# A quantized product feeding a 3-bit feed-forward layer: loads moved to GpSimd, and another order at the passage between the two products

### Which function is being tuned?

```python
def _layernorm(x): ...            # over the last axis, eps 1e-5, no gain

def fake_quant(x, s, z):
    q = jnp.clip(jnp.round(x / s + z), 0.0, 255.0)
    return (q - z) * s

def reference(x, ctx, s1, z1, s2, z2, weight_q3, weight_norm, bias):
    # x: (2, 1024, 2048) f32, ctx: (2, 2048, 2048) f32
    x = x + jnp.matmul(fake_quant(_layernorm(x), s1, z1), fake_quant(ctx, s2, z2))
    # 3-bit codes, 8 of them in 3 bytes, one norm n for each 32 codes
    w = ((unpack_3bit(weight_q3) / 7.0) * (2.0 * n) - n).reshape(2048, 2048)
    return x + jnp.einsum('bsi,oi->bso', _layernorm(x), w) + bias
```

### What does the change do?

GpSimd issues the later loads of `x` and `ctx`, in one program with the add of the first four row tiles; that add now goes by pieces of 512 columns, with `x` in two half-row buffers. The loads of the first batch's rows (`load_y0`) and of the second chunk's weights (`load_weights(1)`) stand earlier in SyncE's program. In sections 6 and 7 the split of row tile 0 (`y_high(0, 0)`) stands behind the rounding of the last piece of `ctx`, and VectorE's splits stand one place later and between other tiles. In sections 1 and 2 TensorE transposes the second tile of `x` behind the third product rather than the second, and from section 3 on the column term is spread behind the first product.

```diff
 # SyncE
-                        sp.wait_ge(stored[n], 16 * RT)
+                        sp.wait_ge(stored[n], 16 * (RT - 1))
...
-                    if i % 2 == 1 and h in (2 * NC, 2 * NC + 1):
-                        load_y0(2 * (h - 2 * NC) + i // 2)
-                    if i == 0 and h == H1 - 2:
+                    if i % 2 == 1 and 2 * NC - 1 <= h <= 2 * NC + 1 and 0 <= 2 * (h - 2 * NC) + i // 2 + 1 < I:
+                        load_y0(2 * (h - 2 * NC) + i // 2 + 1)
+                    if i == I - 1 and h == H1 - 3:
                         load_weights(1)
 # GpSimd
+            def load_ctx(v):
+                b, c, q, slot = v // 16, v // 4 % NC, v % 4, 2 + v % 2
+                pool.wait_ge(ctx_rounded, v - 1)
+                ...
+            def load_x(pair, a):
+                m, slot = 2 * pair + a, 2 * (pair % 2) + a
+                pool.wait_ge(x_rounded, m - 3)
+                ...
-            for i in range(I):
-                if i == 0:
-                    pool.wait_ge(u1T_done, 2 * NT)
-                pool.dma_start(x_row, x_rows[i * P:(i + 1) * P, :]).then_inc(x0_loaded, 16)
-                pool.wait_ge(y0_loaded[i], 16)
-                pool.wait_ge(x0_loaded, 16 * (i + 1))
-                pool.tensor_tensor(y0_in[:, i], y0_in[:, i], x_row, ALU.add).then_inc(x_added, 1)
-                pool.wait_ge(x_added, i + 1)
-                save_x1(i, y0_in[:, i])
+            def load_half(q):
+                i, a = q // 2, q % 2
+                if q >= 2:
+                    pool.wait_ge(x_added, 2 * (q - 1))
+                pool.dma_start(x_half[:, a], x_rows[i * P:(i + 1) * P, a * D // 2:(a + 1) * D // 2]).then_inc(half_loaded[a], 16)
+            def add_first(i):
+                pool.wait_ge(y0_loaded[i], 16)
+                for c in range(NC):
+                    a, k = c // 2, c % 2
+                    pool.wait_ge(half_loaded[a], 16 * (i + 1))
+                    part = y0_in[:, i, c * N:(c + 1) * N]
+                    pool.tensor_tensor(part, part, x_half[:, a, k * N:(k + 1) * N], ALU.add).then_inc(x_added, 1)
+                    if k == 1 and i + 1 < I:
+                        load_half(2 * i + a + 2)
+                pool.wait_ge(x_added, NC * (i + 1))
+                save_x1(i, y0_in[:, i])
+            load_x(4, 0)
+            load_x(4, 1)
+            load_ctx(6)
+            load_x(5, 0)
+            load_x(5, 1)
+            for v in (7, 8, 9):
+                load_ctx(v)
+            load_x(6, 0)
+            load_x(6, 1)
+            for h in range(2, H1 - 3):
+                for a in range(2):
+                    load_ctx(2 * (h + 3) + a)
+                    if h + 5 < RT:
+                        load_x(h + 5, a)
+                if h == 4:
+                    ...                       # the all-reduce of the largest norm
+                if h == 6:
+                    pool.wait_ge(u1T_done, 2 * NT)
+                    load_half(0)
+                    load_half(1)
+                if 8 <= h < 8 + I:
+                    add_first(h - 8)
 # ScalarE: its waits and issues of these loads are gone, and
-                    ctx_step(0)
+                    round_ctx(h + 2, 0)
...
                         transposed_x(h + 2, 1, 1)
+                    round_ctx(h + 2, 1)
                     if s == B * NC - 2 and j == 1:
                         y_high(0, 0)
-                    ctx_step(1)
 # VectorE
                         take_ctx(h + 2, 1, s + 1, j * 2 + 1)
-                        if s == B * NC - 2 and j == 1:
-                            take_y(0, 0)
                         finish_x1(h, 2, s)
...
-                        for i in range(I):
-                            if (j, i) == (0, 0):
-                                take_y(0, 1)
-                            finish_x1(h, i, s)
-                            if (j, i) == (0, 1):
-                                weights_in(1)
-                            if (j, i) == (0, 3):
-                                take_y(0, 2)
+                        if j == 0:
+                            take_y(0, 0)
+                            finish_x1(h, 0, s)
+                            finish_x1(h, 1, s)
+                            take_y(0, 1)
+                            finish_x1(h, 2, s)
+                            weights_in(1)
+                            finish_x1(h, 3, s)
+                        else:
+                            finish_x1(h, 0, s)
+                            finish_x1(h, 1, s)
+                            take_y(0, 2)
+                            finish_x1(h, 2, s)
+                            finish_x1(h, 3, s)
 # TensorE
-                if (j, i) == (0, 1):
+                if (j, i) == (0, 1 if s < WPREP else 0):
                     spread_columns(s)
...
-                        if s in (1, 2) and i < 2:
-                            transpose_x(h + 2, i)
+                        if s in (1, 2) and i % 2 == 0:
+                            transpose_x(h + 2, i // 2)
```

More of the change, by code:

```diff
@@ L104, in build @@
         bias_0 = wtmp[:, 0:N]
-        x_row = rows[:, :].rearrange("p a n -> p (a n)").bitcast(fp32)
+        x_half = rows[:, :].bitcast(fp32)
         x_piece = [scratch[:, 4 * N:5 * N], norms_2[:, :].rearrange("p o n -> p (o n)")]
@@ L160, in build @@
         x_loaded = [sem(f"x_loaded{j}") for j in range(4)]
+        ctx_more = [sem(f"ctx_more{j}") for j in range(2)]
+        x_more = [sem(f"x_more{j}") for j in range(4)]
         resid_loaded = [sem(f"resid_loaded{i}") for i in range(I)]
@@ L182, in build @@
         spread_ready = sem("spread_ready")
-        x0_loaded = sem("x0_loaded")
+        half_loaded = [sem(f"half_loaded{j}") for j in range(2)]
         piece_loaded = [sem(f"piece_loaded{j}") for j in range(2)]
@@ L355, in _ @@
                                    pattern=[[-1, P]], channel_multiplier=1).then_inc(const_set, 1)
-            pool.wait_ge(amax_ready, 1)
-            pool.partition_all_reduce(gmax, amax, P, bass.bass_isa.ReduceOp.max).then_inc(gmax_ready, 1)
+            def load_ctx(v):
+                b, c, q, slot = v // 16, v // 4 % NC, v % 4, 2 + v % 2
+                pool.wait_ge(ctx_rounded, v - 1)
+                src = ctx[b, q * 4 * P:(q + 1) * 4 * P, c * N:(c + 1) * N]
+                pool.dma_start(ctx_in[:, slot].rearrange("p (t n) -> p t n", t=4),
+                               src.rearrange("(t p) n -> p t n", p=P)).then_inc(ctx_more[v % 2], 16)
@@ L359, in save_x1 @@
+            def load_x(pair, a):
+                m, slot = 2 * pair + a, 2 * (pair % 2) + a
+                pool.wait_ge(x_rounded, m - 3)
+                pool.dma_start(x_in[:, slot], x_rows[m * P:(m + 1) * P, :]).then_inc(x_more[slot], 16)
             def save_x1(y, src):
                 pool.dma_start(x1_rows[y * P:(y + 1) * P, :], src).then_inc(x1_saved[y % I], 16)
-            for i in range(I):
-                if i == 0:
-                    pool.wait_ge(u1T_done, 2 * NT)
-                pool.dma_start(x_row, x_rows[i * P:(i + 1) * P, :]).then_inc(x0_loaded, 16)
-                pool.wait_ge(y0_loaded[i], 16)
-                pool.wait_ge(x0_loaded, 16 * (i + 1))
-                pool.tensor_tensor(y0_in[:, i], y0_in[:, i], x_row, ALU.add).then_inc(x_added, 1)
-                pool.wait_ge(x_added, i + 1)
-                save_x1(i, y0_in[:, i])
+            def load_half(q):
[3 more added lines that the diff above has]
+                pool.dma_start(x_half[:, a], x_rows[i * P:(i + 1) * P, a * D // 2:(a + 1) * D // 2]).then_inc(half_loaded[a], 16)
@@ new lines, in _ @@
+            load_x(4, 0)
[13 more added lines that the diff above has]
+                if h == 4:
+                    pool.wait_ge(amax_ready, 1)
+                    pool.partition_all_reduce(gmax, amax, P, bass.bass_isa.ReduceOp.max).then_inc(gmax_ready, 1)
+                if h == 6:
+                    pool.wait_ge(u1T_done, 2 * NT)
+                    load_half(0)
+                    load_half(1)
+                if 8 <= h < 8 + I:
+                    add_first(h - 8)
@@ L374, in load_piece @@
                 if q >= 2:
-                    pool.wait_ge(x_added, I + q - 1)
+                    pool.wait_ge(x_added, I * NC + q - 1)
                 pool.dma_start(x_piece[q % 2], x_rows[y * P:(y + 1) * P, c * N:(c + 1) * N]).then_inc(piece_loaded[q % 2], 16)
@@ L390, in _ @@
                         load_piece(q + 2)
-                pool.wait_ge(x_added, I + (y - I + 1) * NC)
+                pool.wait_ge(x_added, (y + 1) * NC)
                 save_x1(y, y_row)
@@ L396, in _ @@
         def _(act):
[L397 to L408, removed]
             def round_ctx(vp, a):
                 v = vp * 2 + a
-                if isinstance(vp, int) and vp < 2:
-                    slot = (v + 2) % 4
-                    act.wait_ge(ctx_loaded[slot], 16)
-                else:
-                    slot = 2 + a
-                    act.wait_ge(ctx_loaded[slot], vp * 16)
```

(53 more changed lines are left out.)

### Where does the old version spend its time?

How to read it: one execution, slowest core, us unless ns; L and a number is a source line. 1 busy time by engine, 2 the same in 40 slices (tenths; PEclk the granted TensorE clock), 3 DMA queues, 4 the chain that set the end, 5 groups by cost and what they waited for, 6 DMA issues and landing times.

```text
span 990.6 us, 11783 instructions
## 1 busy us (share of the span) xinstructions
PE 936.6 (95%) x4856; PEld 435.8 (44%) x4856; DVE 515.7 (52%) x938; ACT 246.4 (25%) x166; POOL 123.1 (12%) x130
## 2 busy tenths in 40 slices
PE   0798999999886999999999999999999999999998
PEld 0354454444333444444444444444444444444443
DVE  5778845548664989673753515435153351531111
ACT  4787674433442222221111001011010110100000
POOL 0000000033200000005222331130311302000000
PEclk9999999999987999999999999999999999999999
DMA  8898867699647631135877846464454654423210
GB/s 316 299 318 302 293 203 237 216 397 367 219 90 146 172 103 42 44 89 209 229 210 187 224 169 159 133 191 112 168 147 140 167 142 146 106 50 77 64 42 32
DMA packets 129112, 172.27 MB, mean 174 GB/s; under 512 B 76080, under 2 KB 78128, under 8 KB 122288
## 3 DMA queue, kind: packets, MB, share of 16 engines
q1 hardware_dynamic: 41136, 85.74, 27.6%
q10 hardware_dynamic: 81216, 52.43, 20.2%
q0 software_dynamic: 6720, 33.56, 9.4%
HBM read 104.60 MB, written 50.33 MB: 156 GB/s over the span
## 4 chain that ended last, share of the span: by engine, by line
PE 74%; DMA 8%; DVE 7%; issue 5%; ACT 4%; POOL 2%; SPq 0%; ACTq 0%; DVEq 0%; POOLq 0%
PE acc L1083 21%; PE acc L1084 21%; PE acc L1082 21%; PE acc L1049 9%; DMA rows<-in_x 3%; POOL W L368 2%; DVE bn_x L636 1%; ACT full L420 1%; ACT full L428 1%; DMA scratch<-in_L_ffn_weight_norm 1%; DMA W<-x_scratch 1%; DMA yT<-in_ctx 1%; DMA W<-in_x 1%; DMA scratch<-in_L_ffn_bias 1%; DVE W L776 1%
## 5 line engine op out<-in xcount | busy, mean ns | idle before, releaser
L1082 PE MATMUL acc<-W,yT 128*128 128x512 f16 x1024 | 388.1, 379 | 0.0
L1083 PE MATMUL acc<-W,yT 128*128 128x512 f16 x1024 | 388.1, 379 | 0.0
L1084 PE MATMUL acc<-W,yT 128*128 128x512 f16 x1024 | 388.1, 379 | 0.0
L1049 PE MATMUL acc<-W 128*128 128x512 f16 x1024 | 233.7, 386 | 1.4 <-DVE resid L690 1.3
L954 DVE SCALAR_TENSOR_TENSOR resid<-acc,drv,resid 128x512 f32<-128x512 f32 x64 | 48.1, 751 | 306.7 <-PE acc L1084 305.9
L1049 PEld LDWEIGHTS acc<-W 128*128 128x128 f16 x1024 | 99.4, 99 | 123.3 <-issue 10.7
L1084 PEld LDWEIGHTS acc<-W,yT 128*128 128x128 f16 x1024 | 100.2, 98 | 120.8
L1082 PEld LDWEIGHTS acc<-W,yT 128*128 128x128 f16 x1024 | 100.2, 98 | 120.6
L1083 PEld LDWEIGHTS acc<-W,yT 128*128 128x128 f16 x1024 | 100.2, 98 | 120.6
L420 ACT ACTIVATE full<-yT,par,drv 128x2048 int16<-128x2048 f32 x32 | 66.8, 2088 | 16.6 <-DMA yT<-in_ctx 14.7
L488 ACT ACTIVATE rows<-full,small 128x2048 f16<-128x2048 f32 x6 | 23.2, 3865 | 188.9 <-DMA yT<-rows 139.4
(11 more groups left out here) (131 smaller groups left out, 583.0 us busy)
## 6 DMA issues: line engine op xcount, KB each, us to landing
yT<-in_ctx ACTq DMA_DIRECT2D x26, 1024.0 KB, 7.6
x_scratch<-resid SPq DMA_DIRECT2D x64, 256.0 KB, 5.3
resid<-x_scratch SPq DMA_DIRECT2D x64, 256.0 KB, 4.0
out<-resid SPq DMA_DIRECT2D x64, 256.0 KB, 2.5
W<-in_x SPq DMA_DIRECT2D x8, 1024.0 KB, 9.4
W<-in_x ACTq DMA_DIRECT2D x8, 1024.0 KB, 7.5
yT<-in_ctx SPq DMA_DIRECT2D x6, 1024.0 KB, 13.4
full<-x_scratch SPq DMA_DIRECT2D x6, 1024.0 KB, 7.4
```

What stands on the lines that cost most here:

```text
L1049: last = nc.tensor.matmul(acc[i][:, :], u1T_rows(s // NC, r, None)[:, t * P:(t + 1) * P], u2[:, s % 2, t, :], start=(t == 0), stop=(t == T ...
L1082: nc.tensor.matmul(acc[bank][:, :], yh, wh, start=(t == 0), stop=False)
L1083: nc.tensor.matmul(acc[bank][:, :], yh, wl, start=False, stop=False)
L1084: last = nc.tensor.matmul(acc[bank][:, :], yl, wh, start=False, stop=(t == T - 1))
```

### What were the times without the change?

| | before |
|---|---|
| measured time, median of 3 | 995.01 us |
| profiled execution, its own time | 992.53 us |
| its span in the trace | 990.6 us |
| PE (TensorE matmul) busy | 936.6 us, 95% |
| DVE (VectorE) busy | 515.7 us, 52% |
| ACT (ScalarE) busy | 246.4 us, 25% |
| POOL (GpSimd) busy | 123.1 us, 12% |
| DMA | 172.27 MB, mean 174 GB/s |
| q10, q0 (loads issued by ScalarE and GpSimd among others) | 52.43 MB, 33.56 MB |
| chain that ended last | PE 74%, DMA 8%, DVE 7%, issue 5%, ACT 4%, POOL 2% |

### What happened to the run time?

Run time went down by 1.5%.

The changed kernel took 979.42 us (median of 4 runs, 976.29 to 984.26) against 994.37 us before: a ratio of 0.985, 95% interval 0.981 to 0.990, some 15 us less. The first product ended 13.9 us earlier (306.18 us against 320.05 us of the span); the second took 670.4 us in place of 670.5.

What follows compares the result with a forecast made beforehand. TensorE was taken to bound the kernel from about 90 us on; 19 us at the passage plus 4 from transposes less 4 of losses gave about 18 to 19 us: 976.5 us, 8 in 10 between 968 and 989.

Steps and rivals of the forecast that it cites:

- three waits of TensorE at the passage go: Sections 6 and 7: waits for the last ctx piece (5.3 us), norms (7.1) and a finished tile (1.3) go, 13.7 us.
- the clock gives 5 to 6 us more: Last two stretches before the second product: without gaps TensorE's clock, 0.90 and 0.74 before, holds, saving another 5 to 6 us.
- the waits add up one by one: At the passage: the three waits' 13.7 us and the clock's 5 to 6 us were summed to 19 us.
- the later transposes of x save 4 us and cost 2 to 3: Sections 1 and 2: two of five waits for ScalarE go, about 4 us; later ctx and weights' transposes cost 2 to 3.
- 1 us lost to slower loads by GpSimd: Early sections, without spare time: GpSimd's loads may land later than ScalarE's (14.60 against 8.11 us), 1 us of loss.
- counter-case: Ctx loads behind GpSimd's waits and adds make four to six section starts 4 to 6 us late: about 1000 us; slower, 0.09.
- work off the path: GpSimd's adds of the first rows: they end earlier and are off the path; no cost booked for them.

### Why was the prediction right, and which of its terms were not?

**The main cause.** The kernel became faster because of the new order at the passage between the two products, and most of it because the second chunk's weights are loaded one step earlier. With the whole new order and none of the moved loads the ratio was 0.985 (0.981 to 0.989), the same as the full change's 0.985; with the loads and adds moved and the passage as before it was 1.002. That one line, the earlier load of the weights, gave 0.989 (0.987 to 0.992), about 11 us, by itself. In the kernel before, the load was issued at 294.69 us, landed after 9.3 us, VectorE stood still 9.6 us for it and TensorE 7.1 us. Issued a step earlier, and in front of the splits' DMA transposes rather than behind them, it landed in 3.9 us (with the line alone) or 3.5 us (in the full change), and lay ready when VectorE came to it.

**Forecast: three waits of TensorE at the passage go (for the last piece of ctx, for the second chunk's norms, for a finished tile), 13.7 us, and the clock gives 5 to 6 us more; 19 us.** Right in sum: from the start of section 6 to the second product the kernel took 61.95 us in place of 80.21, 18.3 us less, and the granted clock of TensorE in the last 45 us before the second product was 1.00, where it had been 0.90 and 0.74. The clock's part shows in single rows: behind the 7.1 us wait a group of 8 transposes had taken 1.06 us, without it 0.61 us.

**Wrong in that sum: that the waits add up one by one.** With only ScalarE's rounding put first, the 5.3 us wait at section 7 fell to 0.5 us (in part because TensorE itself came late in that execution), and the time did not change (1.001, 0.999 to 1.003): a wait of 5.9 us for the column term stood there in its place, because VectorE makes that term behind the split, and the split waits for the high half that ScalarE now makes later. VectorE's last clip came 3.1 us sooner, its column term not at all (29.1 us behind the fourth row tile's statistics in both). So the rounding can pay only if the splits move too, which no run shows by itself: what all the rest of the order gives beyond the weights' load is the difference of 0.989 and 0.985, some 4 us, which is within the two intervals and still has the later transposes of x in it.

**Forecast: the later transposes of x save 4 us and cost 2 to 3.** Right, though the 7.9 us in five waits that it put into sections 1 and 2 are those of the whole first product: two of the five lie there, 1.78 us each, and each has another 0.22 us behind it. These are gone, and 0.9 us at the end of section 1, 1.6 us and 0.4 us ahead of the first weights' transposes came in their place. From section 1 to section 5 four kernels with the later transposes took 131.2 to 131.4 us, three without them 132.5 to 134.7 (a fifth with them waited 2.3 us at the start of section 1, ran on at a lower clock and took 134.6).

**Forecast: 1 us lost to slower loads by GpSimd.** The loss was elsewhere and larger. The loads landed in 7.9 us, by ScalarE in 7.6. But section 5 grew by 7.0 us, most of it two new waits of TensorE (5.2 us at the start of section 6, 1.5 us for section 5's column term), and the clock behind the longer one (0.87) cost some 2 us more: the opening of section 6, up to the products of its second tile, took 7.1 us (244.23 to 251.30) against 4.7 us for that of section 7. The forecast saw GpSimd's adds as a reason for loads to come late, priced only in its counter-case; it took the adds themselves for work off the path. The step that failed is this one: while an add runs on GpSimd, some of VectorE's instructions are held up. VectorE's clip of ctx took 5.12 us in place of 0.75, from just behind the start of GpSimd's adds (4.91 us) to just behind their end, and TensorE waited 5.2 us for it. An instruction that takes a finished tile out of `acc` was not held up (0.75 us under an add of 4.52 us in the kernel before). It was no accident of one run: the rounding that releases the clip also releases GpSimd's next load, and the add follows that load at once; with the loads moved and the passage as before the clip took 5.13 us under adds of 4.92 us.

The rivals, late loads and DMA traffic, fell with one run: with the adds cut to one column in 512, all loads and waits kept, the clip took 0.74 us, the wait was gone, section 5 took its old 28.92 us and the kernel 971.85 us (0.975). So the adds cost this kernel about 10 us (0.985 less 0.975, each with 0.004 either way), where the change as a whole gained 15; the traces have 9.4 us of it between the start of section 5 and the second product (97.9 against 88.5 us). Without the adds the passage itself took 59.5 us, 20.7 less than before. To start the add only behind the clip did not win this back (0.987, 0.983 to 0.991): the four VectorE instructions that follow then took 6.2 us in place of 2.5, the column term behind them came late, and TensorE waited 5.1 us for that.

The Trainium skill has this on its page "SBUF — State Buffer", in the section "Who interferes with whom": VectorE's second pair of SBUF ports is shared with GpSimd under an exclusive lock, and "the second one to issue fully blocks until the first finishes" (from the summary of the same page). It says so of VectorE instructions in its two-port modes, and of those with two SBUF inputs beside a GpSimd instruction that reads SBUF; that the clip runs in such a mode, no run here shows. The 5.12 us against 0.75 us agree with a block, but the clip was held through four adds and not only to the end of the first.

That 979.4 us lies only 3 us above the forecast 976.5 us is partly luck. Over the first product the passage gave 18.3 us where 19 were forecast, all that stands ahead of section 5 gave 2.6 us where the forecast's gains and losses came to about nothing, and section 5 lost 7.0 us that the forecast did not have: 13.9 us in all, not 18 to 19. The 2.6 us are within the spread between executions: in four traces of kernels that differ up to there in GpSimd's adds at most, section 5 began between 208.3 and 213.4 us.

What remains open is what the moved loads do by themselves. With the loads and adds moved and the passage as before nothing was gained (1.002, 1.000 to 1.004), and the whole new order without them has the same time as the full change (0.985 both). In its trace the order alone was quicker from section 5 to the second product, 93.0 against 97.9 us, though whole-row adds held up clips there too (3.5 and 3.7 us) and section 6 began with a wait of 2.1 us; it came to section 5 2.9 us later, and its second product took 1.6 us more. Whether the moved loads made these last two differences, or the spread between executions did, was not measured.

### What carries over to other kernels?

Look for a load that is issued just before it is asked for, and behind other transfers: to move one line of it forward was worth some 11 of the 15 us here. Before waits are added up, ask of each who would be waited for next; a wait that is only the first of a chain through one engine comes back in another place. And work given to GpSimd is not free because GpSimd is idle: see which VectorE instructions will run beside it, and whether the same event releases both.

### What did the runs show of the hardware that was not expected?

- VectorE under GpSimd's adds: a clip (int16 to fp16 out of SBUF, 128x2048) grew from 0.75 to 5.12 us under four adds of 128x512 back to back, and ended 0.56 us behind the last of them; a 128x512 int32 bitwise and grew from 0.41 to 3.88 us under one add of 128x2048. An instruction that reads TensorE's result (`acc`) kept its 0.75 us under the same add. When the four adds met four short VectorE instructions, these took 1.06 to 2.28 us each in place of 0.42 to 1.22, and the adds 5.49 us in place of 4.91.
- A load of 128 KB took 9.3 us issued behind a DMA transpose (before, and with the rounding put first), and 3.5 to 3.9 us ahead of it (after, with the order alone, and with the load moved alone). That the transpose is the reason is argued from this order, and was not isolated.
- GpSimd as issuer cost the 26 loads of 1 MB little: 0.8 us each to issue, and 7.9 us in the median to land against 7.6 us by ScalarE. The Trainium skill, on the page "SBUF — State Buffer", section "SBUF: two separate sides", warns that DMAs issued by GpSimd starve while VectorE runs in a mode that uses the shared ports. No stall of that kind shows in these medians, with VectorE busy 53.5 of the 65 us between 60 and 125 us; how much of that time VectorE spent in such a mode, no run here shows.
